# Layer norms: VectorE adds the two feature tiles, and one averaging matmul takes the sum, for the mean and for the variance

### What is the reference?

```python
def _ln(x, g, b):                                   # second layer; those of layers 1 and 4 are alike
    m = jnp.mean(x, axis=-1, keepdims=True)
    v = jnp.var(x, axis=-1, keepdims=True)
    return (x - m) * jax.lax.rsqrt(v + EPS) * g + b

x = _attn(_ln(x, g1, b1), _ln(x, g1, b1), Wq1, Wk1, Wv1, Wo1, bo1) + x
x = _attn(_ln(x, g2, b2), context, Wq2, Wk2, Wv2, Wo2, bo2) + x
x = _geglu_ff(_ln(x, g3, b3), Wp, bp, Wf, bf) + x

def rmsnorm(x, w, eps=1e-05):                       # third layer
    return x * jax.lax.rsqrt(jnp.mean(x * x, axis=-1, keepdims=True) + eps) * w
```

### Which lines change?

The mean takes one matmul (two instructions) instead of two: VectorE first adds the two tiles into the buffer of the squares (`dve_sum`). The squares are divided: ScalarE squares tile 0, VectorE squares tile 1 and adds the two (`dve_squares`, called at the end of `dve_centre`), and the variance takes one matmul. The calls of `dve_sum` stand in VectorE's program right ahead of the centring, behind the residual; that of the next sample's n1 stands inside the self attention of the sample before (`beside`). For nf, `dve_squares` stands ahead of the final norm, with x itself as input. 32 norms are run, 28 of them with a mean.

```diff
--- before.py
+++ after.py
@@ -340,34 +340,49 @@
                 return bank(self.prog.bank_of(job))
 
 
-            def pe_mean(self, pe, name, src, ready):
+            def pe_mean(self, pe, name, buffers):
 
                 p = self.prog
-                pe.wait_ge(*ready)
                 bk, emptied = self.lin.take(f"{name} mean", p.dve, f"{name} centred {ND - 1}")
                 if emptied:
                     pe.wait_ge(*emptied)
-                for k in range(ND):
-                    mm = nc.tensor.matmul(bk, mean_w, src[:, k, :], start=k == 0, stop=k == ND - 1)
-                mm.then_inc(pe_done, p.pe.step(f"{name} mean"))
+                pe.wait_ge(dve_done, p.dve.at(f"{name} sum"))
+                nc.tensor.matmul(bk, mean_w, buffers[1][:, 0, :], start=True, stop=True)\
+                    .then_inc(pe_done, p.pe.step(f"{name} mean"))
 
             def pe_var(self, pe, name, buffers):
                 p = self.prog
                 bk, emptied = self.lin.take(f"{name} var", p.act, f"{name} log")
                 if emptied:
                     pe.wait_ge(*emptied)
-                for k in range(ND):
-                    pe.wait_ge(act_done, p.act.at(f"{name} squares {k}"))
-                    mm = nc.tensor.matmul(bk, mean_w, buffers[1][:, k, :], start=k == 0, stop=k == ND - 1)
-                mm.then_inc(pe_done, p.pe.step(f"{name} var"))
+                pe.wait_ge(dve_done, p.dve.at(f"{name} squared"))
+                nc.tensor.matmul(bk, mean_w, buffers[1][:, 0, :], start=True, stop=True)\
+                    .then_inc(pe_done, p.pe.step(f"{name} var"))
 
             def act_squares(self, act, name, buffers, src=None):
                 p = self.prog
-                for k in range(ND):
-                    if src is None:
-                        act.wait_ge(dve_done, p.dve.at(f"{name} centred {k}"))
-                    nc.scalar.activation(buffers[1][:, k, :], (buffers[0] if src is None else src)[:, k, :], ACT.Square)\
-                        .then_inc(act_done, p.act.step(f"{name} squares {k}"))
+                if src is None:
+                    act.wait_ge(dve_done, p.dve.at(f"{name} centred 0"))
+                nc.scalar.activation(buffers[1][:, 0, :], (buffers[0] if src is None else src)[:, 0, :], ACT.Square)\
+                    .then_inc(act_done, p.act.step(f"{name} squares 0"))
+
+            def dve_sum(self, dve, name, buffers, src):
+                p = self.prog
+                dve.wait_ge(dve_done, p.dve.n)
+                nc.vector.tensor_tensor(buffers[1][:, 0, :], src[:, 0, :], src[:, 1, :], ALU.add)\
+                    .then_inc(dve_done, p.dve.step(f"{name} sum"))
+
+            def dve_squares(self, dve, name, buffers, src=None):
+                p = self.prog
+                if src is None:
+                    dve.wait_ge(dve_done, p.dve.at(f"{name} centred 1"))
+                x = (buffers[0] if src is None else src)[:, 1, :]
+                nc.vector.tensor_tensor(buffers[1][:, 1, :], x, x, ALU.mult)\
+                    .then_inc(dve_done, p.dve.step(f"{name} squares 1"))
+                dve.wait_ge(dve_done, p.dve.at(f"{name} squares 1"))
+                dve.wait_ge(act_done, p.act.at(f"{name} squares 0"))
+                nc.vector.tensor_tensor(buffers[1][:, 0, :], buffers[1][:, 0, :], buffers[1][:, 1, :], ALU.add)\
+                    .then_inc(dve_done, p.dve.step(f"{name} squared"))
 
             def act_rstd(self, act, name, buffers):
                 p = self.prog
@@ -384,6 +399,7 @@
                 for k in range(ND):
                     nc.vector.tensor_tensor(buffers[0][:, k, :], src[:, k, :], self.full(f"{name} mean"), ALU.subtract)\
                         .then_inc(dve_done, p.dve.step(f"{name} centred {k}"))
+                self.dve_squares(dve, name, buffers)
 
             def dve_scale(self, dve, name, buffers, g, shift):
                 p = self.prog
@@ -589,7 +605,7 @@
                     if i - 3 in plan.ends:
                         weigh(plan.ends[i - 3])
 
-            def dve_self(self, dve, name, plan, dst, bias=None):
+            def dve_self(self, dve, name, plan, dst, beside):
 
                 p = self.prog
 
@@ -614,18 +630,16 @@
 
                 def output(g):
                     dve.wait_ge(pe_done, p.pe.at(f"{name} w {plan.closing[g]}"))
-                    if bias is None:
-                        nc.vector.tensor_copy(dst[:, g, :], self.full(f"{name} o {g}"))\
-                            .then_inc(dve_done, p.dve.step(f"{name} o {g} out"))
-                    else:
-                        nc.vector.tensor_scalar(dst[:, g, :], self.full(f"{name} o {g}"), bias[:, g:g + 1], None,
-                                                ALU.add).then_inc(dve_done, p.dve.step(f"{name} o {g} out"))
+                    nc.vector.tensor_copy(dst[:, g, :], self.full(f"{name} o {g}"))\
+                        .then_inc(dve_done, p.dve.step(f"{name} o {g} out"))
 
                 for i in range(plan.n + 5):
                     if i < plan.n:
                         maximum(i)
                     if 1 <= i <= plan.n:
                         inverse(i - 1)
+                    if i == plan.n:
+                        beside()
                     if 2 <= i < plan.n + 2:
                         for u in (2 * i - 4, 2 * i - 3):
                             if not plan.by_act(u):
@@ -1032,7 +1046,7 @@
                             values2(0, 0)
                             values2(0, 1)
                         if a is None:
-                            st.pe_mean(pe, "0 n1", x_of(0), (x_here[0], x_count(1, 0)))
+                            st.pe_mean(pe, "0 n1", early)
                         if b is not None:
                             pe.wait_ge(act_done, pr.act.at(f"{b} l0 up 7 out"))
                             st.pe_linear(pe, f"{b} l0 down", w0("w2", 8, D), wide0[b % 2], 8, [0], pr.dve)
@@ -1067,7 +1081,7 @@
                             keys2(n)
                             values2(n, 0)
                         if a is not None:
-                            st.pe_mean(pe, f"{a} n0", a0(a), (act_done, pr.act.at(f"{a} o0 1 out")))
+                            st.pe_mean(pe, f"{a} n0", norm0(a))
                         if n is not None:
                             values2(n, 1)
                         if a is not None:
@@ -1093,7 +1107,7 @@
                     for b, a in turns:
                         if b is not None:
                             if a is not None:
-                                st.pe_mean(pe, f"{a} n1", x_of(a), (x_here[a % 2], x_count(1, a)))
+                                st.pe_mean(pe, f"{a} n1", early)
                             pe.wait_ge(dve_done, pr.dve.at(f"{b} s1 o 7 out"))
                             st.pe_linear(pe, f"{b} o1", mat(w1a, W1A["o"], 8, D), q1, 8, [0], pr.dve)
                             if a is not None:
@@ -1107,7 +1121,7 @@
                                 st.pe_linear(pe, f"{a} q1", mat(w1a, W1A["q"], 2, INNER), st.ln, 2, tiles, pr.act)
                         queries([0])
                         if b is not None:
-                            st.pe_mean(pe, f"{b} n2", x_of(b), (dve_done, pr.dve.at(f"{b} o1 1 out")))
+                            st.pe_mean(pe, f"{b} n2", late)
                         queries([1, 2])
                         if b is not None:
                             st.pe_var(pe, f"{b} n2", late)
@@ -1125,7 +1139,7 @@
                             st.pe_cross(pe, f"{b} x2", q2, kbd1, vbd1, True, keys)
                             pe.wait_ge(dve_done, pr.dve.at(f"{b} x2 o 7 out"))
                             st.pe_linear(pe, f"{b} o2", mat(wo2, 0, 8, D), q2, 8, range(2), pr.dve)
-                            st.pe_mean(pe, f"{b} n3", x_of(b), (dve_done, pr.dve.at(f"{b} o2 1 out")))
+                            st.pe_mean(pe, f"{b} n3", late)
                         else:
                             for u in range(8):
                                 keys(u)
@@ -1338,6 +1352,8 @@
                             for u in range(8):
                                 total0(a, u)
                         else:
+                            dve.wait_ge(x_here[0], x_count(1, 0))
+                            st.dve_sum(dve, "0 n1", early, x_of(0))
                             st.dve_centre(dve, "0 n1", early, x_of(0))
                         if b is None:
                             values2(0, 0)
@@ -1357,6 +1373,8 @@
                             keys0(n)
                             values2(n, 0)
                         if a is not None:
+                            dve.wait_ge(act_done, pr.act.at(f"{a} o0 1 out"))
+                            st.dve_sum(dve, f"{a} n0", norm0(a), a0(a))
                             st.dve_centre(dve, f"{a} n0", norm0(a), a0(a))
                         if n is not None:
                             values2(n, 1)
@@ -1378,6 +1396,7 @@
```

(23 more changed lines are left out.)

### What does the profiler show before the change?

One profiled execution on the slowest core, in us unless ns is written; L12 is line 12 of the kernel. 1 busy time (PEld: TensorE's weight loads), 2 busy tenths in 40 slices (PEclk: granted clock), 3 DMA queues, 4 the chain that ended last, 5 costly groups with the idle time before them and its releaser, 6 DMA issues. The chain is left out here.

```text
span 4391.5 us, 51599 instructions
## 1 busy us (share of the span) xinstructions
PE 3728.9 (85%) x16536; PEld 1938.9 (44%) x16536; DVE 3031.7 (69%) x4136; ACT 2374.2 (54%) x4513; POOL 2115.3 (48%) x2144
## 2 busy tenths in 40 slices
PE   8999999999988678888888878888888768878887
PEld 4444444444444244444444444444444434344442
DVE  5425436364363399999999999999999956464553
ACT  2334323333232477777777677776777636355462
POOL 1003112031030378887788877887888833132130
PEclk9999999999999799999999999999999989999999
DMA  3010000000000533223332233322432110000000
GB/s 148 36 60 1 1 20 1 10 10 1 15 1 0 143 92 87 75 82 94 92 87 73 79 94 87 87 84 79 112 87 80 48 47 1 6 1 7 1 6 5
DMA packets 134299, 224.03 MB, mean 51 GB/s; under 512 B 19152, under 2 KB 118736, under 8 KB 125200
## 3 DMA queue, kind: packets, MB, share of 16 engines
q1 hardware_dynamic: 134032, 220.74, 17.2%
HBM read 190.45 MB, written 30.24 MB: 50 GB/s over the span
## 5 line engine op out<-in xcount | busy, mean ns | idle before, releaser
L2085 POOL TENSOR_TENSOR m_db<-m_u,m_bb 128x512 f32<-128x512 f32 (+1 forms) x1280 | 1465.7, 1165 | 398.4 <-DVE m_hh L2036 395.9
L2036 DVE TENSOR_TENSOR_SCAN m_hh<-psum,m_kept,m_db 128x512 f32<-128x512 f32 (+1 forms) x1024 | 1195.9, 1204 | 24.0 <-ACT psum L1812 23.0
L1812 ACT ACTIVATE psum<-m_dt,m_am 128x512 f32<-128x512 f32 (+1 forms) x1280 | 818.7, 645 | 316.9 <-DVE m_hh L2036 314.0
L1741 PE MATMUL psum<-cst,m_hh 128*128 128x128 f32 x4608 | 651.5, 282 | 318.3 <-DVE m_yt L2051 241.9
L1741 PEld LDWEIGHTS psum<-cst,m_hh 128*128 128x128 f32 x4608 | 522.0, 144 | 727.9 <-DVE m_yt L2051 492.6
L1751 PE MATMUL psum<-m_ys,cst 128*128 128x512 f32 x1024 | 542.0, 611 | 0.0
L2051 DVE SCALAR_TENSOR_TENSOR m_yt<-psum,m_bc,m_yt 128x512 f32<-128x512 f32 x600 | 439.2, 732 | 51.2 <-PE psum L1741 48.8
L798 POOL TENSOR_SCALAR a_pr<-a_pr,a_ri 128x512 f32<-128x512 f32 x256 | 174.7, 695 | 607.9 <-DVE a_ri L612 607.9
L1824 ACT ACTIVATE m_ys<-psum,m_bc 128x512 f32<-128x512 f32 x512 | 346.2, 676 | 32.9 <-PE psum L1741 31.3
L798 POOL TENSOR_SCALAR c_pr<-c_pr,c_ri 128x512 f32<-128x512 f32 x256 | 172.9, 695 | 361.4 <-DVE c_ri L731 361.4
L652 ACT ACTIVATE a_pr<-psum,a_mx 128x512 f32<-128x512 f32 x256 | 173.7, 684 | 267.1 <-DVE a_mx L602 267.1
(11 more groups left out here) (245 smaller groups left out, 5663.8 us busy)
## 6 DMA issues: line engine op xcount, KB each, us to landing
m_bb<-b_rows SPq DMA_DIRECT2D x48, 1024.0 KB, 4.7
m_bb<-b_rows SPq DMA_DIRECT2D x32, 768.0 KB, 4.4
m_xr<-x_line SPq DMA_DIRECT2D x120, 192.0 KB, 4.1
m_xr<-x_line SPq DMA_DIRECT2D x128, 160.0 KB, 3.7
m_xr<-x_line SPq DMA_DIRECT2D x128, 128.0 KB, 3.4
m_xr<-x_line SPq DMA_DIRECT2D x128, 96.0 KB, 3.6
x_line<-m_yg SPq DMA_DIRECT2D x32, 192.0 KB, 3.5
m_wa<-w_in SPq DMA_DIRECT2D x4, 1376.0 KB, 7.4
```

The lines of the kernel that those rows point to most:

```text
L1741: mm = nc.tensor.transpose(s[:, e * P:(e + 1) * P], hh[:, (DS * g + n) % HH, e, t * P:(t + 1) * P], ident)
L1812: nc.scalar.activation(bank(DECAY[u % len(DECAY)])[:, 0:w], dt[:, g % 2, e, 0:w], ACT.Exp, scale=am[:, layer_of(g) % 2, e * DS + n:e * DS ...
L2036: nc.vector.tensor_tensor_scan(hh[:, (DS * g + n) % HH, e, 0:w], bank(DECAY[u % len(DECAY)])[:, 0:w], db[:, u % 4, 0:w], kept[:, n, e:e + ...
L2085: nc.gpsimd.tensor_tensor(db[:, u % 4, 0:w], us[:, g % 2, e, 0:w], bb[:, at % 2, n % 4, 0:w], ALU.mult).then_inc(pool_done, pr.pool.step(f ...
```

### How long did it take before?

| | before |
|---|---|
| time, median of 3 | 4389.56 us |
| the three times | 4388.86, 4389.56, 4398.58 us |
| span of the profiled execution | 4391.5 us |
| TensorE busy | 3728.9 us (85%) |
| VectorE busy | 3031.7 us (69%) |
| ScalarE busy | 2374.2 us (54%) |
| GpSimd busy | 2115.3 us (48%) |

### Faster or slower?

Slower: a run takes 0.70% more time than it did.

| | before | after |
|---|---|---|
| time, median | 4391.21 us (4 runs) | 4423.03 us (4 runs, 4421.99 to 4424.62) |
| ratio after/before | | 1.0070, 95% interval 1.0058 to 1.0082 |
| span of the profiled execution | 4391.5 us | 4421.4 us |
| TensorE busy | 3728.9 us | 3713.5 us |
| VectorE busy | 3031.7 us | 3095.5 us |

The change costs 0.7%, some 31 us. The prediction had +10 us, and 4,412 us as the top of its range.

A forecast was written before the change was run, and what follows sets the result against it. It took TensorE as busy for 88 to 92% of the first stage, and VectorE as in the chain in the last. Terms: -12 + 4 + 17.5 = about +10 us; predicted 4,400 us, range 4,388 to 4,412.

The forecast's parts named there:

- -8 us for the first block: Layer norms of the first stage: -12 us from three norms, +4 us from the norm whose chain sets the turn's end.
- +17.5 us for the last one: Last stage, VectorE in the chain itself: three turns give +16 us, the first and last turns +1.5 us.
- TensorE's clock: Last stage, slower side: longer idle keeps half speed for more of the next product; 2 us in some four places, 4,408 us.
- The chain over VectorE in the last block: Turn boundaries of the last stage: added sums and squares queue on VectorE, so the query product starts about 4.2 us later.
- The fourth norm of the last block: Last stage: this norm has its squares ahead of the context's masks on VectorE, +1.2 us.
- The first and the last turn of the last block: Last stage, outside the three turns put at +16 us: these two turns give +1.5 us.
- The norm of the cross attention layer: First stage: its sum stands on VectorE behind the product's copy; its chain sets the turn's end; +1.0 in four turns, +4.
- The three norms of the second layer: First stage, three turns: longer variance chain hidden, TensorE's saving stays, about 1.7, 1.3 and 1.0 us per turn.
- The last turn, which has no second sample beside it: First stage: the longer variance chain isn't hidden there, about +0.5 us each for the norms.

### Why was the prediction wrong?

The main cause: at the three boundaries between turns of the last block, where the final RMS norm and the first layer norm of one sample meet the second layer norm of the sample before, VectorE's added squares and sums for these three norms stand one behind the other in the chain, and TensorE, waiting up to 4.65 us for them, drops to half clock for the matmuls that follow. The change made the kernel slower by 0.7% (1.0058 to 1.0082); the last block grew from 811.1 to 838.6 us. With the change undone for these three norms only, the last block took 812.4 us, so 26.2 of its 27.5 us are theirs.

The prediction summed -8 us for the first block and +17.5 us for the last one, +9.5 us in all; the two profiled executions are 29.9 us apart. Of the 20.4 us between, 10.0 us are in the last block (27.5 us), 8.7 us in the first (+0.7 us), and 1.7 us in the middle one, in which nothing was changed. Two terms of the sum failed: TensorE's clock, which it left out, was 11.6 us, and the first block's saving of 8 us did not come. Mending either alone would have left the forecast at 4412 us or under.

Point by point:

- **The chain over VectorE in the last block: right in mechanism and size.** It was put at +4.2 us to the start of the query product at each boundary. With TensorE kept at full clock by useless matmuls the stretch from residual to query product grew from 12.15 to 16.37 us, by 4.22 us. That the two agree so closely is in part luck: the prediction counted three added operations ahead of the final norm and seven more behind it, and the program has three and five, eight in all. Over the three boundaries, whole change with fillers (the useless matmuls) against kernel before with fillers, it is 568.98 - 556.00 = 13.0 us, where the prediction had some 16 us with its part for the fourth norm, the one behind the cross attention. Each added sum or product takes 0.69 us. The Trainium skill, "VectorE: DVE Perf Modes", section "The TRN2 errata", gives (N + 151)/0.96 ns for a float32 `tensor_tensor` add of N elements; for 512 that is 691 ns, and the trace agrees with 0.69 us.
- **TensorE's clock: named, but left out of the sum. This is the main step that failed.** The prediction had it as the way to the slower side, with 2 us in four places and 4,408 us in all; the likeliest case had nothing for it. The three boundaries cost 24.6 us without fillers (559.76 to 584.35 us) and 13.0 us between the two filled kernels, so 11.6 us are the clock's, 3.9 us at each. This rests on one profile of each of the four kernels; in the changed kernel the three boundaries look alike (the waits of 4.65 us and its like add up to 13.9 us over the three). At the first boundary the granted clock was 0.67 without fillers and 1.00 with them. The same two-instruction averaging took 2.05 us instead of 1.14 us, and the eight instructions of the next product 6.6 us (3728.75 to 3735.35) instead of 3.5 us (3736.35 to 3739.89). The clock was already in the rows of the kernel before: weight loads 0.86 us apart instead of 0.43 us. The change made three waits longer (from none, 1.17 us and none to 3.06, 4.65 and 1.37 us; the one ahead of the query product fell from 2.11 to 1.29 us), and took half of the matmuls away that stood between them. No run tells what each of the two does to the clock. The Trainium skill, "TensorE: Matmul & The Clock Gate", section "Terms", puts the penalty at the throttled time multiplied by one less the ratio of the clock. By an estimate from the granted clock the last block has about 87 us more at half clock (184 less 97), and that rule would make 44 us of them, more than the whole 27.5 us by which it grew. The trace doesn't agree, and the measurement decides. TensorE was busy for 649 of the block's 839 us, and half clock costs nothing while it waits; that this is the whole difference isn't shown.
- **The fourth norm of the last block at +1.2 us in each of three turns: wrong.** With it alone changed in the last block the trace has +1.3 us in all four turns together.
- **The first and the last turn of the last block at +1.5 us: too low.** They have +2.9 us: the first 1.2 us less (26.3 to 25.1 us to the first query product's eviction), the last 4.1 us more (225.0 to 229.1 us), at a granted clock of 0.91 instead of 0.95. No run has fillers in that last turn.
- **The first block at -8 us: wrong, it gave nothing back.** The trace has 1444.7 us before and 1445.4 us after; the kernels with the whole change in the first block had 1445.4 to 1448.4 us, and the two with the old one 1444.7 and 1448.2 us. With the change in the first block alone the kernel took 4398.36 us beside 4392.39 us, 6 us more and clear of the scatter (1.0002 to 1.0020). The norm of the cross attention layer cost half more than expected: ahead of its first run the kernel is 0.8 us ahead, at the end of the fourth turn 5.3 us behind, which is 1.4 to 1.6 us a turn and 6.1 us in all (predicted 1.0 and 4). The three norms of the second layer gave 9.9 us back from there to the last turn, from 5.3 us behind to 4.6 us ahead (predicted some 13). The last turn, which has no second sample beside it, lost 5.7 us instead of about 1. There the mean granted clock from 1300 to 1400 us fell from 0.90 to 0.81:
```profile
1300.00:1400.00 100.00, 77.32 (x223) 38.79 (x222) 33.78 (x57) 21.69 (x35) 8.33 (x8) 0.90 0.00 0
```
```profile
1300.00:1400.00 100.00, 70.86 (x202) 33.82 (x201) 37.86 (x62) 20.47 (x33) 8.32 (x8) 0.81 0.00 0
```
(kernel before, then the kernel after). That the clock is the cause there too is argued from these rows and wasn't tried with fillers in that block.
- **Halves taken one by one would not have shown it.** The sums for the means alone cost 6.8 us in the last block, the divided squares alone 9.3 us, both together 27.5 us. The sum for the mean of the next sample's norm keeps TensorE waiting 3.79 us instead of 1.17 us, and the squares in front of it make that 4.65 us, with more waits beside it.

What stays open: the middle block, in which nothing was changed, took 2135.7 and 2136.9 us in the two kernels with the old norms and 2137.2 to 2140.8 us in the six with changed ones. No run tells whether that is more than scatter. Nor does one tell what takes the 6 us when only the first block is changed, or the last turn's 4.1 us.

### What carries over to other kernels?

Moving an addition from matmul accumulation to VectorE trades 0.86 us of TensorE for 0.69 us of VectorE and a hand-over; where the norm is a chain across engines and VectorE's queue is in order, lay out that queue at the place where two samples meet and add up what stands ahead of the instruction the chain waits for. Where TensorE's waits grow, give the clock a term of the sum and not only a tail: here it was about as large as the chain itself (11.6 beside 13.0 us). And a saving that is counted where TensorE has other work must be counted against the turn that has none: the first block gained 9.9 us and lost 5.7 us of it in its last turn.

### What did the runs show of the hardware?

Useless matmuls in TensorE's waits (5, 9, 2 and 2 of 128x256) held the granted clock at 1.00 through a boundary where it was 0.67 without them, and took 15.4 us off three boundaries of the changed kernel (584.35 to 568.98 us), though the chain over the other engines is not a step shorter. In the kernel before, where the waits are 1 to 2 us, 2 and 4 of them took 3.8 us off the same stretch in the trace, and the total was the same within its interval (0.9986 to 1.0003). In the first turn of the last block, where TensorE waits for weights and its granted clock is 0.50 without fillers, the same fillers cost time: the first query product was evicted 31.4 us after the block's start with fillers (3617.16 - 3585.73) and 25.1 us after it without (3607.95 - 3582.81).
